# The first load of a fused four-block Flamingo kernel, split into pieces

### What does this kernel compute?

```python
x = x + jnp.tanh(g_xattn[0]) * _L0_xattn_ref(_layernorm(x), ctx_1024, Wq, bq, Wk, bk, Wv, bv, Wp, bp)
x = x + jnp.tanh(g_ffn[0]) * _L0_ffn_ref(_layernorm(x), router_weight, expert_bias, w1, w2, sw1, sw2)
...

def _L0_xattn_ref(x, y, Wq, bq, Wk, bk, Wv, bv, Wp, bp):    # 16 heads of 8
    q = softmax(_heads(x @ Wq.T + bq), axis=-1)
    k = softmax(_heads(y @ Wk.T + bk), axis=-1)
    v = _heads(y @ Wv.T + bv)
    k_cumsum = sum(k, axis=-2, keepdims=True)
    D_inv = 1.0 / sum(q * k_cumsum, axis=-1, keepdims=True)
    kv = einsum('bhnd,bhne->bhde', k, v)
    out = q + einsum('bhnd,bhde->bhne', q, kv) * D_inv
    return merge_heads(out) @ Wp.T + bp

def _L2_ffn_ref(x, Wr, br, W1, b1, W2, b2):
    probs = softmax(x @ Wr + br, axis=-1)
    ...
```

### What does the change do?

`first` keeps its place in SBUF without `rows0`. SyncE issues it in three pieces (by columns: the x of batches 0 and 1; everything behind x; the x of batches 2 and 3), and the bias rows go as one row of 640 values into one partition, as the third of the four transfers. TensorE, ScalarE and VectorE wait for the first three transfers (16 each on one semaphore, 48), and VectorE waits for the fourth before the statistics of batch 2. The products that add bias rows have a contraction of one row instead of 128.

```diff
 PACKS = {
-    "first": [("x", NT * C), ("ctxT", B * KEYS), ("wq0", C), ("wkv0", 2 * C), ("rows0", 5 * C), ("ident", P),
+    "first": [("x", NT * C), ("ctxT", B * KEYS), ("wq0", C), ("wkv0", 2 * C), ("ident", P),
               ("headmask", H), ("gain", 8)],
...
-        row0 = w("rows0").rearrange("p (k c) -> p k c", c=C)
+        row0 = sb("rows0", [1, 5, C])
...
         @block.sync
         def _(sp):
-            for pk in ["first", "attn", "moe0a", "moe0b", "mix", "moe2"]:
+            half = NT * C // 2
+            for a in (slice(0, half), slice(2 * half, None)):
+                sp.dma_start(ctx_in["first"][:, a], packed["first"][:, a]).then_inc(load["first"], 16)
+            sp.dma_start(row0[:].rearrange("p k c -> p (k c)"), packed["rows0"]).then_inc(load["first"], 16)
+            a = slice(half, 2 * half)
+            sp.dma_start(ctx_in["first"][:, a], packed["first"][:, a]).then_inc(load["x_late"], 16)
+            for pk in ["attn", "moe0a", "moe0b", "mix", "moe2"]:
                 sp.dma_start(ctx_in[pk], packed[pk]).then_inc(load[pk], 16)
...
-                            mm(bank(LBANK)[:, 0:NT * E2], ones[:],
-                               row0[:, 4, 0:E2].unsqueeze(1).broadcast_to([P, NT, E2]), start=True, stop=False,
+                            mm(bank(LBANK)[:, 0:NT * E2], ones[0:1, :],
+                               row0[:, 4, 0:E2].unsqueeze(1).broadcast_to([1, NT, E2]), start=True, stop=False,
                                skip_group_check=True)
...
             def setup_kv0():
-                pe.wait_ge(load["first"], 16)
+                pe.wait_ge(load["first"], 48)
                 pe.wait_ge(sig["consts"], 1)
                 for j in range(2):
                     o = bank(4 + j)[:, 0:2 * C]
-                    mm(o, ones[:], row0[:, 1:3, :], start=True, stop=False)
+                    mm(o, ones[0:1, :], row0[:, 1:3, :], start=True, stop=False)
...
-                    mm(o, ones[:], row0[:, 0, :], start=True, stop=False)
+                    mm(o, ones[0:1, :], row0[:, 0, :], start=True, stop=False)
...
-                    mm(o, ones[:], row0[:, 3, :], start=(j == 0), stop=False, skip_group_check=True)
+                    mm(o, ones[0:1, :], row0[:, 3, :], start=(j == 0), stop=False, skip_group_check=True)
...
-            act.wait_ge(load["first"], 16)
+            act.wait_ge(load["first"], 48)
...
                 keys0_less(0)
                 keys0_less(1)
+                dve.wait_ge(load["x_late"], 16)
                 ln_stats(0, 2)
...
-            dve.wait_ge(load["first"], 16)
+            dve.wait_ge(load["first"], 48)
...
     def first_rows(parts):
-        a = np.zeros((P, len(parts) * C), np.float32)
+        a = np.zeros((1, len(parts) * C), np.float32)
...
+    packs["p_rows0"] = np.ascontiguousarray(a["rows0"])
```

More of the change, by code:

```diff
@@ L237, in sem @@
             return ctx.enter_context(nc.semaphore(name))
-        load = {pk: sem("load_" + pk) for pk in list(PACKS) + list(LATER) + ["mixw", "gqa"]}
+        load = {pk: sem("load_" + pk) for pk in ["x_late"] + list(PACKS) + list(LATER) + ["mixw", "gqa"]}
         load_ints = sem("load_ints")
```

### Where does the old version spend its time?

The page is one execution under the profiler, slowest core; times in us unless marked ns, Lnnn a source line. Parts: engine busy times, 40 slices in busy tenths (PEclk is TensorE's granted clock), DMA queues, the critical chain, the costliest instruction groups (busy, mean ns, idle before and its releaser), DMA issues.

```text
span 478.9 us, 7274 instructions
## 1 busy us (share of the span) xinstructions
PE 409.2 (85%) x2358; PEld 310.8 (65%) x2358; DVE 316.9 (66%) x875; ACT 258.5 (54%) x583; POOL 245.3 (51%) x258
## 2 busy tenths in 40 slices
PE   3685998889989968987889999898869999598797
PEld 2575786667857634556778776564446998266687
DVE  4866647584989548889867557766767203679853
ACT  1556666746767738754565453434514784344442
POOL 1362889796789939933864452423410001276720
PEclk9797999999999999998999999998978999889999
DMA  8600000003545544000000000020400000000001
GB/s 350 290 1 0 1 1 1 1 0 81 173 134 163 164 175 177 2 1 1 0 2 1 1 1 2 0 83 40 157 21 0 1 0 2 0 2 0 0 1 46
DMA packets 7542, 24.90 MB, mean 52 GB/s; under 512 B 1424, under 2 KB 2192, under 8 KB 6608
## 3 DMA queue, kind: packets, MB, share of 16 engines
q1 hardware_dynamic: 7504, 24.43, 14.5%
HBM read 23.77 MB, written 0.66 MB: 51 GB/s over the span
## 4 chain that ended last, share of the span: by engine, by line
PE 43%; POOL 22%; DVE 20%; issue 10%; ACT 4%; DMA 1%; POOLq 0%; DVEq 0%; ACTq 0%
POOL rounded_scores L569 8%; PE banks L982 6%; POOL rounded_probsT L569 4%; POOL rounded_pair L569 4%; PE banks L1162 3%; DVE smax L2206 2%; DVE ln_h L1922 2%; PE banks L989 2%; PE banks L1287 2%; PE banks L1295 2%; DVE scores L2332 2%; PE banks L1071 2%; DVE ln_stats L1906 2%; PE banks L1370 1%; PE banks L1412 1%
## 5 line engine op out<-in xcount | busy, mean ns | idle before, releaser
L493 POOL TENSOR_TENSOR ln_rstd<-ln_var_eps,half_neg 128x2 f32<-128x2 f32 x31 | 21.8, 704 | 106.2 <-DVE ln_var_eps L1911 105.7
L1642 ACT ACTIVATE scores<-scores 128x512 f32<-128x512 f32 x48 | 30.3, 631 | 52.7 <-DVE scores L2207 30.1
L569 POOL TENSOR_TENSOR rounded_scores<-scores,rounded_probsT 128x512 fp32r<-128x512 f32 x32 | 42.6, 1333 | 8.8 <-ACT rounded_probsT L1736 8.5
L519 POOL TENSOR_TENSOR scores<-scores 128x192 f32<-128x192 f32 x54 | 32.2, 596 | 20.8 <-ACT scores L1785 15.0
L989 PEld LDWEIGHTS banks<-in_first,scores 128*128 128x128 f32 x192 | 23.8, 143 | 27.2 <-issue 18.4
L1785 ACT ACTIVATE scores<-banks,gates_tok 128x192 f32<-128x192 f32 x70 | 25.2, 417 | 26.1 <-PE banks L1073 24.6
L2137 DVE TENSOR_TENSOR scores<-region,banks 128x512 f32<-128x512 f32 x32 | 21.9, 686 | 25.1 <-ACT region L1728 13.6
L1736 ACT CAST rounded_probsT<-scores 128x512 fp32r<-128x512 f32 x48 | 29.6, 617 | 14.3 <-DVE scores L2137 14.1
L1939 DVE SCALAR_TENSOR_TENSOR in_first<-banks,tanh_gain,in_first 128x256 f32<-128x256 f32 x30 | 14.2, 474 | 32.3 <-PE banks L1322 24.3
L1525 ACT COPY probsT<-banks 128x512 f32<-128x512 f32 x48 | 28.0, 582 | 12.6 <-PE banks L989 12.2
L2332 DVE SCALAR_TENSOR_TENSOR scores<-banks,gates_tok,scores 128x192 f32<-128x192 f32 x58 | 24.1, 417 | 16.0 <-PE banks L1073 11.1
(11 more groups left out here) (338 smaller groups left out, 1220.7 us busy)
## 6 DMA issues: line engine op xcount, KB each, us to landing
region<-gates_dram SPq DMA_DIRECT2D x64, 128.0 KB, 3.0
in_moe0a<-p_moe0a SPq DMA_DIRECT2D x1, 2176.0 KB, 12.0
in_moe0b<-p_moe0b SPq DMA_DIRECT2D x1, 2176.0 KB, 16.7
w_high<-p_mixw SPq DMA_DIRECT2D x1, 2048.0 KB, 7.6
in_moe0b<-p_moe2b SPq DMA_DIRECT2D x1, 2048.0 KB, 8.0
in_moe0a<-p_moe2a SPq DMA_DIRECT2D x1, 2048.0 KB, 7.6
w_high<-p_gqa SPq DMA_DIRECT2D x1, 1408.0 KB, 5.9
in_first<-p_first SPq DMA_DIRECT2D x1, 1228.0 KB, 5.4
```

Source lines behind the costliest of these rows:

```text
L519: tt(o, a, Z3[:, n % RING3, :], ALU.add).then_inc(sig["z_sum"], 1)
L569: tt(E_lo[i % 4], mid[:, i % 2, :], E_hi[i % 4].bitcast(F32), ALU.subtract).then_inc(sig["h_lo"], 1)
L1642: A(S[:, i % 6, :], S[:, i % 6, :], ACT.Exp, scale=1.0 if s == 4 else SCALE[s])\
```

### How long did it take before?

| what | value |
| --- | --- |
| median of three runs | 479.5 us (479.07 to 480.04) |
| the profiled execution | 480.64 us, span 478.9 us |
| mean granted TensorE clock over the span | 0.961 |
| PE / DVE / ACT / POOL busy | 85% / 66% / 54% / 51% |
| chain that ended last, by engine | PE 43%, POOL 22%, DVE 20%, issue 10%, ACT 4%, DMA 1% |
| first piece of that chain | the transfer in_first<-p_first, from 0.72 us, 5.37 us long |
| first issue of `first` / `attn` / `moe0a` by SyncE | 0.72 / 1.16 / 1.63 us |

### What was expected?

The prediction took the kernel to be bound at the start by its first load: 1.5 us saved less 0.3 us for issues, 479.5 - 1.2 = 478.3 us, 8 times in 10 between 477.4 and 479.4 us.

### Did it help?

Slower: a run takes 1.1% more time than it did.

The changed kernel took 485.68 us as the median of five executions against 479.68 us before; the ratio is 1.011, 95% interval 1.0087 to 1.0134. It is slower by about one per cent, where 1.2 us less had been forecast. Its executions fall in two groups: three of 484.5 to 485.7 us carry the ratio, two were near 493.5 us, and the trace shown is of one of those (493.37 us, span 491.5 us). So its losses are somewhat larger than those of the ratio.

The account below looks back on a forecast made before the run.

Parts of the forecast that it names:

- the first load sets the start, and its pieces land 1.2 us earlier: Kernel start: engines wait for the first load until 6.1 us; less data saves 1.5 us, less 0.3 us, net 1.2 us.
- two lone transfers: First load estimate: transfers differing by 640 KB and 1.7 us give 376 KB per us with some 2.15 us fixed.
- the extra issues: First load: two more issues ahead of the last waited-for piece, charged 0.3 us because earlier pieces are still moving.
- nearly all of the head start reaches the end: Whole kernel: other work keeps its order and hangs on the first load, so nearly all of 1.2 us reaches the end.
- the late x and the expert weights don't wait: Early transfers: late x lands long before its use at 9.6 us; expert weights, with 320 KB less ahead, move forward too.
- the bias products stream as many columns as before, so they cost nothing: Bias products on TensorE: the same number of columns streams as before, so the forecast gave them no gain or cost.
- the granted clock as the way to slower, 2.5 us for one more slow stretch: Shifted work meets one more slow 10 us stretch (0.69 against 0.97): about 2.5 us, giving 480.8 us; slower had chance 0.10.

### Why was the prediction wrong?

**The main cause.** The change made the kernel slower because its bias products have one row and stand alternately with products of 128 rows. With the load left in pieces and the bias products put back on 128 rows the kernel took 478.19 us, 0.9961 of the time before (0.993 to 0.9991); the full change took 485.68 us, 1.011 (1.0087 to 1.0134). With the load left whole and one-row products alone it took 494.61 us, 1.0261 (1.0184 to 1.0338). So the one-row products alone turned a gain of 0.4 to 3.4 us into a loss of 5 us or more. They cost time in two ways: each passage between a product of one row and one of 128 rows took 0.29 us at the slow clock, and in the traced executions of the change TensorE stayed at the slow clock until they were over.

**Step: the first load sets the start, and its pieces land 1.2 us earlier.** Right, and a little small. VectorE began at 4.69 us instead of 6.20, 1.51 us earlier. The estimate had taken 1.5 us from the speed of two lone transfers and charged 0.3 us for the extra issues; that charge didn't show.

**Step: nearly all of the head start reaches the end.** With the load in pieces and 128-row products the router product, the first of the expert layer, started 1.53 us earlier (29.97 against 31.50 us), and the median was 0.39% lower, 1.9 us of 479.7 with an interval of 0.4 to 3.4 us. So the size came out within a wide interval, but the path isn't shown. In the one traced execution of that kernel (480.89 us) 1.9 us of lead at 352 us were gone at 368.4 us. A run of 16 products began 1.74 us earlier there, took 6.24 us instead of 4.52 and ended when it had ended in the kernel before. The granted clock there was 0.72 against 0.82 from 360 to 370 us.

**Step: the late x and the expert weights don't wait.** Right for the late x: VectorE went on to the statistics of batch 2 at 10.07 us without a wait for it. The expert weights did not move forward as forecast. Before, they landed 12.0 us after their issue at 1.63 us, at about 13.6 us; in the change it was 11.1 us after 2.85 us, at about 14.0 us. Nothing waited for them there, as ScalarE was later itself (it cast them at 15.05 us). With the load in pieces and 128-row products it waited 0.74 us for them and cast them at 14.01 us, and the router product still kept its lead of 1.53 us.

**Step: the bias products stream as many columns as before, so they cost nothing.** This is the step that failed. It counted columns, and columns were indeed no dearer: two one-row products side by side took 1.14 us up to the next group, which is twice the 0.43 us of a 128-column product at the slow clock and one time 0.29 us. What it left out is the passage between products of one row and of 128 rows: 0.29 us at the slow clock, 0.20 us at the fast one, in either direction. Each bias product stands between 128-row products, so each brings up to two passages. The traces show what is lost in one. Between two products of 128 rows the next weight load starts 0.21 us ahead of its product, while the last product is still running; at a passage the load starts only with its product, after a gap of 0.22 us. The Trainium skill, TensorEngine Tiling (Array Packing), section Tiling Modes, says that "Changing tiling mode (not just tile) drains the TensorE"; the trace agrees, if one row beside 128 counts as another mode, with 0.72 us for a product that took 0.43 us before and no weight load running under the product ahead of it.

**How far that goes.** In the trace of the change, of an execution of 493.37 us, 11.3 us were lost up to the router product (9.8 us later, after a head start of 1.5 us). Up to the first bias product of the output projection it was 3.0 us (1.5 us late instead of 1.5 us early). The keys and values gave 0.75 us of this and the queries of batch 0 gave 0.88 us, with three passages of 0.29 us in each (of those in the keys and values 0.13 us went into a shorter wait). The queries of batch 1 gave 1.37 us: three passages again, and 0.5 us because before the change the clock had come up at 15.3 us, in the middle of them. From there to the router 16 products on the chain give 16 x 0.29 = 4.6 us. That leaves 11.3 - 3.0 - 4.6 = 3.7 us, which is the clock: before, the same products took 0.22 us from 26.4 us on, and in the change they never got beyond the slow level, 0.43 us without the passage. Together the passages make some 7.1 us and the clock 4.2 us.

**Why the clock stayed low.** With eight more 128-row products ahead of the load the full change had a granted clock of 0.50 from 12 to 40 us, though PE was busy 15.96 of the 16 us from 24 to 40. With the same eight and 128-row bias products it was 0.50 from 12 to 24 us as well, but 0.89 in 24 to 30 us. So busy time as the profile counts it did not raise the clock while most of the products alternated (16 of 0.72 us in those 16 us). It didn't lower it either: with the one-row products two by two the clock had come up at about 23 us, and it stayed at the fast level through those that followed. The Trainium skill, TensorE: Matmul & The Clock Gate, section Part 1, says that the array starts throttled and that activity releases it; the trace agrees for 128-row products (the distance fell from 0.43 to 0.22 us in a run of them) and shows 15.96 us of busy time without a release while most of them alternated. Whether it is the gap at each passage or the 127 idle rows that count against it wasn't separated.

**Step: the granted clock as the way to slower, 2.5 us for one more slow stretch.** The way named was near the truth, but the reason was not. The shift in time alone did meet more slow clock late in the kernel with the load in pieces and 128-row products, as told above, but that ate the head start and no more: its median was 478.19 us. The low clock that made the change slower came with the one-row products, was longer than 10 us, and stood beside the passages, which were the larger part.

**What stays open.** The change took about 485 us in some executions and about 493 us in others, and only long ones were traced. The kernel with one-row products side by side, with times from 482.45 to 491.02 us, was traced in its shortest, and there the clock had risen at about 23 us, ahead of its remaining bias products. That suggests that the moment of the rise makes the difference; no pair of traces of one kernel shows it. An estimate agrees: the 7.1 us of passages less the head start of 1.5 us put the change at no more than 485.3 us without any loss by the clock, near its short executions.

The two parts of the change don't add up either. One-row products with the load whole cost 12.5 us by the ratio, but with the load in pieces, which alone gained, the full change was 5.3 us slower by one ratio and 9.0 us by the other (1.011 and 1.0188). The four executions with the load whole lie between 488.67 and 501.52 us, and the traced one, the longest, lost a part of its time after 300 us at a lower granted clock.

### What carries over to other kernels?

Before a product is made to contract over fewer rows, look at its neighbours: the columns cost the same, but each passage to another number of rows cost 0.29 us here (0.20 at the fast clock), and in the traces with one-row products alternating one by one TensorE, once at half its clock, stayed there until the passages were over. A bias row can arrive as 2.5 KB and still be added on all 128 rows, if the rest of the tile is zeroed on the chip while the load is on its way. That half of the change is worth keeping, though its gain of 0.4 to 3.4 us is small and can be lost again where later work only meets more of the slow clock. When a change has a part that seems free, cost it from the distance between its instructions, not from its columns.

### What did the runs show of the hardware?

- The passage costs 0.29 us at the slow clock and 0.20 us at the fast one, the same before a one-row and before a 128-row product, and whether the product has 128 columns (0.72 = 0.43 + 0.29 us) or 256 (1.14 = 0.85 + 0.29 us). At each passage the weight load starts with its product and not 0.21 us ahead of it.
- Products of 64 rows beside those of 128 show the same sign. In the kernel with eight products more and 128-row bias products, the weight load of the first 64-row product starts with the product, at 14.47 us, after a gap of 0.23 us, and the 128-row product ahead of it took 0.56 us instead of 0.43.
- A lead can be lost to the clock. 16 products begun 1.74 us earlier, at 362.16 us, ended when they had ended before: the clock came up some 2 us later, in the window of 365 to 366 us instead of 363 to 364 us.
- The granted clock in the profile can't be read in the stretch ahead of its first recorded change. In the changed kernel it shows 1.00 from 24 to 40 us, while products stood 0.72 us apart; in the same kernel with eight products more, whose clock had risen and fallen before, the same distance of 0.72 us comes with 0.50. The distance of equal products is the surer sign.
- Raising the clock ahead of the first load bought nothing: it was up by about 5 us, and after a wait of 2.22 us for ScalarE PE was back at the slow level. With 128-row bias products it lasted through a wait of 2.42 us and was back at the slow level by 12 us.
